# Two-layer graph transformer on one core: the edge of VectorE's loop is moved by 45 instructions, the order of its work kept

## The chip, the cores and the metric

The kernel runs on 1 core of one Trainium2 chip. The metric is the device time of one execution in microseconds (us), as the median of several runs. The engines are TensorE (PE in the profile; its weight loads are PEld), VectorE (DVE), ScalarE (ACT), GpSimd (POOL) and SyncE (SP), which only issues DMAs. Each has an instruction stream of its own and a sequencer that reads it; they meet only at semaphores. In the views a "q" behind an engine's name (DVEq) is its sequencer.

## The reference, cut to what matters

Two attention layers over 128 graphs of 128 nodes with 256 features, 8 heads of 32:

```python
# layer 0
q, k, v = (x @ Wq + bq), (x @ Wk + bk), (x @ Wv + bv)          # heads of 32
attn = softmax(where(adj == 0, -inf, q k^T / sqrt(32)))
x = layernorm((attn @ v) @ Wo + bo + x) * gamma + beta
# layer 1
nx = layernorm(x) * ln1_g + ln1_b
attn = softmax(q k^T / sqrt(32) + where(adj > 0, 0.1 * adj * adj, -inf))
x1 = x + (attn @ v) @ wo + bo
out = x1 + gelu(layernorm(x1) @ w1 + b1) @ w2 + b2             # 256 -> 1024 -> 256
```

All of it is float32. A product of two float32 matrices is made of three on TensorE: each operand is split into a high part and the low rest ("hi" and "lo" in the names), and hi*hi, hi*lo and lo*hi are summed.

## The kernel before

Four graphs make one block of work (G = 4, 512 rows), and there are NB = 32 blocks. The work is one software pipeline over blocks: iteration i does layer 0 of block i (X), layer 1 of blocks i-1 and i-2 (Y) and the feed-forward part of blocks i-3 and i-2. Each engine has its own `body(i)`, in which the order of its steps is written out by hand. Nothing reorders them afterwards: what each step waits for is a semaphore count worked out from `JOBS`, the list of TensorE's jobs with the PSUM bank that each one fills.

`iterate(eng, body, prepare)` runs the body of each engine in three parts. Iterations -1 to 4 are written out instruction by instruction, iterations 5 to 30 are one hardware loop (`eng.Fori(FIRST_FULL, LAST_FULL + 1)`, so 26 passes), and iterations 31 to 34 are written out again. In the loop the counts that a step waits for hang on i, and the sequencer works them out in registers (FUSED_REGOPS and ALU_OP in the views, at the lines of `need`, `filled`, `out_lo` and so on). The loop's own instructions stand at line 223: an ALU_OP that counts i up, the COMPARE_BRANCH back, and the first register operation of the next pass. Each engine has its own loop with its own edge; the engines don't meet there.

The steps of VectorE that matter here:

- `mask_scores(l, b, g, c)`: takes a PSUM bank of scores of graph g and half c of the heads, adds the mask and keeps the row maximum. One event instruction that carries the waits (line 707) and four pairs of a custom instruction and a read of its accumulator (line 710).
- `out_lo(l, b, half)`: the low part of the attention output (line 737, tile `otl`), which frees the bank and which TensorE's `out_proj(l, b, half)` reads.
- `lo("T1", ...)`, `recip`, `residual`, `copy_pt`, `norm_stats`, `norm_rows`, `qk_lo`: low part of a transposed tile (744), reciprocal of the softmax sums (725), residual addition (782), copy of transposed probabilities (730), the layer norm's statistics (795 to 803) and its rows (810), low parts of q and k (759, 763).
- `flipped(...)` only waits.

TensorE's order around the place of the change is `... values(Y, i - 2, 1); flip(X, i, 0, 0); flip(X, i, 0, 1); out_proj(Y, i - 2, 0); out_proj(Y, i - 2, 1); qkv(Y, i - 1, 0); qkv(Y, i - 1, 1); flip(X, i, 1, 0); ... scores(X, i, 3); values(X, i, 0); qkv(Y, i - 1, 4) ...`.

Of the kernel before, what the change touches and what calls it, by code (L numbers as in the profile page):

```python
# [27 lines left out]
X, Y = 0, 1  # L28
# [56 lines left out]
def program(nc, x, xT, adj, w):  # L85
    ctx = ExitStack()
    with ctx:
# [531 lines left out]
        def _(dve):  # L619
# [59 lines left out]
            def mask0(b):  # L679
                if exists(b):  # L680
                    dve.wait_ge(adj0_loaded, 16 * (b + 1))
                    ts(m0[:, :, :], m0[:, :, :].bitcast(I32), 0, BIG, ALU.is_equal, ALU.mult)\
                      .then_inc(mask0_done, 1)
# [14 lines left out]
            def mask_scores(l, b, g, c):  # L698
                if exists(b):
                    at_start = isinstance(b, int) and b == 0 and l == 0 and g == 0  # L700
                    if at_start and c == 0:
                        second_weights()
                    if g == 0 and c == 0:
                        dve.wait_ge((mask0_done, mask1_done)[l], b + 1)
                    m = (m0, m1)[l]
                    src = filled(dve, b, f"S{l}", 2 * g + c)
                    dve.sem_inc(carried, 1)
                    for j in range(HC):
                        h = c * HC + j
                        last = nc.vector.tensor_tensor_reduce(  # L710
                            out=pm[:, g % 2, h, :], in0=src[:, j * N:(j + 1) * N],
                            in1=m[:, g, :], scale=1.0, scalar=3e38, op0=ALU.add, op1=ALU.min,
                            accum_out=nmax[:, g % 2, h:h + 1])
                    last.then_inc(free_of(f"S{l}", 2 * g + c), 1)
                    if at_start and c == 1:
                        third_weights()

            def flipped(l, b, g, c):
                if exists(b):
                    filled(dve, b, f"F{l}", 2 * g + c)  # L720

            def recip(l, b, g):
                if exists(b):
                    dve.wait_ge(exp_done[l], 2 * slot(b, g) + 2)
                    nc.vector.reciprocal(rinv[:, g % 2, :], rsum[:, g % 2, :]).then_inc(rinv_done[l], 1)  # L725

            def copy_pt(l, b, g):
                if exists(b):
                    src = filled(dve, b, f"F{l}", 2 * g + 1)
                    nc.vector.tensor_copy(pt[:, g % 2, HC:H, :], src[:, :].rearrange("p (h q) -> p h q", h=HC))\  # L730
                      .then_inc(free_of(f"F{l}", 2 * g + 1), 1)

            def out_lo(l, b, half):
                if exists(b):
                    dve.wait_ge(ot_hi[l], 2 * b + half + 1)
                    cols_h = slice(2 * half * N, 2 * (half + 1) * N)
                    tt(ot[1][:, :, cols_h], bank_of(f"V{l}", half)[:, :].rearrange("p (c t) -> p c t", c=C),
                       ot[0][:, :, cols_h].bitcast(F32), ALU.subtract).then_inc(free_of(f"V{l}", half), 1)

            def lo(name, b, c):  # L740
                if exists(b):
                    src = bank_of(name, c)
                    dve.wait_ge(act_hi[int(name[1])], C * b + c + 1)
                    tt(act[1][:, c, :], src[:, :], act[0][:, c, :].bitcast(F32),  # L744
                       ALU.subtract).then_inc(free_of(name, c), 1)

            def x_lo(b, c):
                if exists(b):
                    dve.wait_ge(act_hi[0], C * b + c + 1)
                    tt(act[1][:, c, :], xTr[:, c, :], act[0][:, c, :].bitcast(F32), ALU.subtract)\  # L750
                      .then_inc(act_lo0, 1)

            def qk_lo(l, b, n):
                if exists(b):
                    c = n % C
                    src = bank_of(f"QKV{l}", n)
                    dve.wait_ge(qk_hi[l], 4 * b + n + 1)
                    if n < 2:
                        nc.vector.scalar_tensor_tensor(q[l][1][:, c, :], src[:, :], nbq[:, l, c:c + 1],  # L759
                                                       q[l][0][:, c, :].bitcast(F32), ALU.add, ALU.subtract)\  # L760
                          .then_inc(free_of(f"QKV{l}", n), 1)
                    else:
                        nc.vector.scalar_tensor_tensor(hf[:, c, :], src[:, :], bk[:, l, c:c + 1],
                                                       hf[:, c, :], ALU.add, ALU.subtract)\
                          .then_inc(free_of(f"QKV{l}", n), 1)

            def v_out(l, b, j):
                if exists(b):
                    src = filled(dve, b, f"QKV{l}", 4 + j)
                    nc.vector.tensor_copy(v[l][:, 2 * j:2 * j + 2, :],  # L770
                                          src[:, :].rearrange("p (g n) -> p g n", g=2))\
                      .then_inc(free_of(f"QKV{l}", 4 + j), 1)
# [32 lines left out]
            def norm_rows(k, b):  # L805
                src, out = NORMS[k]
                if exists(b):
                    dve.wait_ge(rstd_done[k], b + 1)
                    for g in range(G):
                        last = ts(out[:, g, :], src[:, g, :], mv[:, k, g, 0:1], rstd[:, k, g:g + 1],  # L810
                                  ALU.subtract, ALU.mult)
                    last.then_inc(xhat_done[k], 1)

            def split_h(b, m):
                if exists(b):
                    dve.wait_ge(h_hi, FC * b + m + 1)
                    taken(dve, b, "MLP1", m)
                    tt(hh[1][:, m, :], hf[:, m % 2, :], hh[0][:, m, :].bitcast(F32),  # L818
                       ALU.subtract).then_inc(h_lo[0], 1)

            def body(i):
                qk_lo(Y, i - 2, 3); mask_scores(X, i - 1, 3, 1); v_out(Y, i - 2, 0); v_out(Y, i - 2, 1)
                recip(X, i - 1, 3); lo("T2", i - 3, 0); mask_scores(Y, i - 2, 0, 0); lo("T2", i - 3, 1)
                out_lo(X, i - 1, 0); flipped(X, i - 1, 2, 1); mask_scores(Y, i - 2, 0, 1); copy_pt(X, i - 1, 2)
                copy_pt(X, i - 1, 3); flipped(X, i - 1, 3, 0); mask_scores(Y, i - 2, 1, 0); flipped(X, i - 1, 3, 1)
                mask_scores(Y, i - 2, 1, 1); recip(Y, i - 2, 0); split_h(i - 3, 0); mask0(i); out_lo(X, i - 1, 1)
                split_h(i - 3, 2); split_h(i - 3, 4); split_h(i - 3, 6); x_lo(i, 0); x_lo(i, 1)
                residual("WO0", i - 1, 0); residual("WO0", i - 1, 1); norm_stats(0, i - 1); flipped(Y, i - 2, 0, 0)
                mask_scores(Y, i - 2, 2, 0); recip(Y, i - 2, 1); qk_lo(X, i, 0); norm_rows(0, i - 1); qk_lo(X, i, 1)
                qk_lo(X, i, 2); flipped(Y, i - 2, 0, 1); mask_scores(Y, i - 2, 2, 1); copy_pt(Y, i - 2, 0)  # L830
                qk_lo(X, i, 3); flipped(Y, i - 2, 1, 0); mask_scores(Y, i - 2, 3, 0); recip(Y, i - 2, 2)
                flipped(Y, i - 2, 1, 1); mask_scores(Y, i - 2, 3, 1); v_out(X, i, 0); copy_pt(Y, i - 2, 1)
                residual("MLP2", i - 3, 0); norm_stats(1, i - 1); mask1(i - 1); recip(Y, i - 2, 3)
                flipped(Y, i - 2, 2, 0); mask_scores(X, i, 0, 0); out_lo(Y, i - 2, 0); copy_pt(Y, i - 2, 2)
                flipped(Y, i - 2, 2, 1); mask_scores(X, i, 0, 1); residual("MLP2", i - 3, 1); norm_rows(1, i - 1)
                flipped(Y, i - 2, 3, 0); mask_scores(X, i, 1, 0); recip(X, i, 0); copy_pt(Y, i - 2, 3)
                flipped(Y, i - 2, 3, 1); mask_scores(X, i, 1, 1); lo("T1", i - 1, 0); v_out(X, i, 1)
                flipped(X, i, 0, 0); mask_scores(X, i, 2, 0); out_lo(Y, i - 2, 1); lo("T1", i - 1, 1); recip(X, i, 1)
                flipped(X, i, 0, 1); mask_scores(X, i, 2, 1); residual("WO1", i - 2, 0); residual("WO1", i - 2, 1)
                copy_pt(X, i, 0); norm_stats(2, i - 2); qk_lo(Y, i - 1, 0); copy_pt(X, i, 1); recip(X, i, 2)  # L840
                norm_rows(2, i - 2); qk_lo(Y, i - 1, 1); qk_lo(Y, i - 1, 2); mask_scores(X, i, 3, 0)

            iterate(dve, body, {FIRST: first_weights})

# [127 lines left out]
```

## Time and profile before

| | |
|---|---|
| median of 3 runs | 2228.32 us (2228.02 to 2230.29) |
| profiled execution | 2228.32 us, its span in the trace 2226.4 us |
| PE busy | 2157.5 us (97%) |
| ACT, DVE, POOL busy | 1820.4, 1740.2, 1403.7 us |
| mean granted clock of TensorE | 0.989 |
| VectorE's loop | first branch at 349.5 us, last one at 2018.7 us |

The span counts from the first instruction to the last one; 1.9 us of the execution lie outside it. Busy time of an engine leaves out its sequencer's instructions. A row of the chain names the work that the end of the kernel hung on, in order of time.

### The profile page before, as it was taken

What the parts mean: (1) busy time and instruction counts of PE and PEld (TensorE: products, weight loads), DVE (VectorE), ACT (ScalarE), POOL (GpSimd) and SP (SyncE); (2) the same over time, 40 slices, a digit from 0 to 9 for tenths busy, and PEclk for the clock granted to TensorE, in tenths of its full rate; (3) what the DMA queues carried; (4) which work ended last, traced back from release to release, by engine and by line L of the source; (5) the groups of instructions that cost most, each with busy time, mean ns of one, the idle gap of its engine ahead of it and who ended that gap; (6) DMA issues with size and microseconds to landing.
All of it is one profiled execution on the core that took longest, in us unless ns stands there. A gap on an engine that the chain in (4) does not pass through costs nothing.

```text
span 2226.4 us, 59626 instructions
## 1 busy us (share of the span) xinstructions
PE 2157.5 (97%) x19008; PEld 1896.4 (85%) x19008; DVE 1740.2 (78%) x7045; ACT 1820.4 (82%) x5774; POOL 1403.7 (63%) x1037
## 2 busy tenths in 40 slices
PE   6889999999999999999999999999999999999987
PEld 5678888888888888888888888888888888888876
DVE  5788777888777888777888777888777888777863
ACT  4688889888889888889888889888889888889863
POOL 2566666666667666667666667666667666667652
PEclk7899999999999999999999999999999999999999
DMA  4101101101101101101101101101101101100000
GB/s 130 32 27 39 35 15 39 38 28 38 33 14 38 38 28 38 33 14 37 38 28 38 33 15 37 38 28 38 33 16 36 38 28 38 33 17 26 25 11 20
DMA packets 80766, 72.77 MB, mean 33 GB/s; under 512 B 3008, under 2 KB 72256, under 8 KB 80704
## 3 DMA queue, kind: packets, MB, share of 16 engines
q1 hardware_dynamic: 80704, 71.98, 10.7%
q8 instruction: 34, 0.56, 0.1%
q14 instruction: 28, 0.23, 0.0%
HBM read 55.20 MB, written 16.78 MB: 32 GB/s over the span
## 4 chain that ended last, share of the span: by engine, by line
PE 88%; DVE 6%; issue 2%; ACT 2%; POOL 2%; DMA 0%; SPq 0%; DVEq 0%; POOLq 0%
PE ps L402 62%; PE ps L384 11%; PE ps L371 8%; PE ps L395 4%; PE ps L413 3%; DVE r L810 2%; DVE q1l L759 1%; ACT pm L522 1%; DVE pm L710 0%; DVE xy L810 0%; POOL kp1l L877 0%; POOL kp0l L877 0%; POOL y L916 0%; PE ps L344 0%; DVE pt L730 0%
## 5 line engine op out<-in xcount | busy, mean ns | idle before, releaser
L522 ACT ACTIVATE pm<-pm,nmax 128x128 f32<-128x128 f32 x2048 | 795.0, 391 | 136.2 <-DVE nmax L710 132.2
L869 POOL TENSOR_TENSOR pm<-pm,rinv 128x512 f32<-128x512 f32 x512 | 526.9, 1045 | 404.3 <-DVE rinv L725 403.4
L710 DVE CUSTOM_DVE_ANT_0 pm<-ps,m 128x128 f32<-128x128 f32 x2048 | 464.6, 284 | 116.8 <-PE ps L384 109.3
L522 ACT ACTIVATION_READ_ACCUMULATOR pm<-pm,nmax 128x1 f32 x2048 | 387.7, 189 | 0.0
L384 PE MATMUL ps<-ident,pm 128*128 128x128 f32 x2048 | 300.3, 279 | 13.4 <-POOL pm L869 7.3
L402 PE MATMUL ps<-w2h,hh 128*128 128x256 f32 x1024 | 292.7, 286 | 3.1 <-issue 3.1
L922 POOL TENSOR_TENSOR hl<-hf,hh 128x512 fp32r<-128x512 f32 x128 | 165.4, 1292 | 194.7 <-ACT hf L599 194.7
L402 PE MATMUL ps<-w2l,hh 128*128 128x256 f32 x1024 | 287.0, 280 | 0.0
L402 PE MATMUL ps<-w2h,hl 128*128 128x256 f32 x1024 | 287.0, 280 | 0.0
L384 PEld LDWEIGHTS ps<-ident,pm 128*128 128x128 f32 x2048 | 232.1, 142 | 54.3 <-issue 17.9
L530 ACT ACTIVATE pt<-ps 128x512 f32<-128x512 f32 x256 | 150.9, 590 | 151.1 <-PE ps L384 151.1
L402 PE MATMUL ps<-acth,w1h 128*128 128x512 f32 x512 | 212.5, 415 | 4.0 <-DVE actl L744 3.0
L402 PE MATMUL ps<-actl,w1h 128*128 128x512 f32 x512 | 202.8, 396 | 0.0
L402 PE MATMUL ps<-acth,w1l 128*128 128x512 f32 x512 | 202.5, 396 | 0.0
L730 DVE COPY pt<-ps 128x512 f32<-128x512 f32 x256 | 173.9, 680 | 34.9 <-PE ps L384 34.9
L402 PEld LDWEIGHTS ps<-w2h,hh 128*128 128x128 f32 x1024 | 192.9, 188 | 5.0 <-issue 3.7
L402 PEld LDWEIGHTS ps<-w2l,hh 128*128 128x128 f32 x1024 | 193.0, 189 | 1.2
L402 PEld LDWEIGHTS ps<-w2h,hl 128*128 128x128 f32 x1024 | 192.9, 188 | 0.0
L818 DVE TENSOR_TENSOR hl<-hf,hh 128x512 fp32r<-128x512 f32 x128 | 90.4, 706 | 127.9 <-ACT hf L599 127.9
L593 ACT ACTIVATE hh<-ps,b 128x512 fp32r<-128x512 f32 x256 | 181.8, 710 | 5.2 <-PE ps L402 4.1
L599 ACT ACTIVATE hf<-ps,b 128x512 f32<-128x512 f32 x256 | 182.6, 713 | 0.0
L710 DVE DVE_READ_ACCUMULATOR2_ANT nmax<- 128x1 f32 x2048 | 169.1, 83 | 0.0
(149 smaller groups left out, 6317.5 us busy)
## 6 DMA issues: line engine op xcount, KB each, us to landing
xTr<-in_xT SPq DMA_DIRECT2D x32, 512.0 KB, 3.6
xy<-in_x SPq DMA_DIRECT2D x32, 512.0 KB, 3.9
out<-x SPq DMA_DIRECT2D x32, 512.0 KB, 2.9
m<-in_adj SPq DMA_DIRECT2D x32, 256.0 KB, 2.8
a<-in_adj SPq DMA_DIRECT2D x32, 256.0 KB, 4.2
r<-in_wo SPq DMA_DIRECT2D x2, 256.0 KB, 5.9
x<-in_w SPq DMA_DIRECT2D x1, 512.0 KB, 8.0
v<-in_w SPq DMA_DIRECT2D x1, 512.0 KB, 6.9
```

The lines of the kernel that those rows point to most:

```text
L371: last = mm(outs[c][:, pair_of].rearrange("p (h n) -> p h n", h=2), q[l][hq][rows, k, gs], kp[l][hk][rows, k, :, gs], start=(t == 0), stop ...
L384: last = nc.tensor.transpose(out[:, j * N:(j + 1) * N], pm[:, g % 2, c * HC + j, :], ident[:, :])
L402: last = mm(out, pick(parts[a], c), wpick(wparts[b], c), start=(n == 0), stop=(n == len(terms) - 1))
L522: last = nc.scalar.activation(pm[:, g % 2, h, :], pm[:, g % 2, h, :], ACT.Exp, bias=nmax[:, g % 2, h:h + 1], scale=-1.0, accum_out=rsum[:, ...
L530: nc.scalar.activation(pt[:, g % 2, 0:HC, :], src[:, :].rearrange("p (h q) -> p h q", h=HC), ACT.Copy).then_inc(free_of(f"F{l}", 2 * g), 1)
L593: nc.scalar.activation(hh[0][:, m, :], src[:, :], ACT.Gelu, bias=b1[:, m:m + 1])\
L599: nc.scalar.activation(hf[:, m % 2, :], src[:, :], ACT.Gelu, bias=b1[:, m:m + 1])\
L710: last = nc.vector.tensor_tensor_reduce(out=pm[:, g % 2, h, :], in0=src[:, j * N:(j + 1) * N], in1=m[:, g, :], scale=1.0, scalar=3e38, op0 ...
L730: nc.vector.tensor_copy(pt[:, g % 2, HC:H, :], src[:, :].rearrange("p (h q) -> p h q", h=HC))\
L818: tt(hh[1][:, m, :], hf[:, m % 2, :], hh[0][:, m, :].bitcast(F32), ALU.subtract).then_inc(h_lo[0], 1)
L869: tt(pm[:, g % 2, hs, :], pm[:, g % 2, hs, :], rinv[:, g % 2, hs].rearrange("p (h a) -> p h a", a=1).to_broadcast([P, HC, N]), ALU.mult).t ...
L922: tt(hh[1][:, m, :], hf[:, m % 2, :], hh[0][:, m, :].bitcast(F32), ALU.subtract).then_inc(h_lo[1], 1)
```

## The change

VectorE's body is written from another point. What stood at the end of `body(i)`, from `out_lo(Y, i - 2, 1)` to `mask_scores(X, i, 3, 0)`, now stands at the head of `body(i + 1)`, with every index one less. The sequence of steps that VectorE goes through from the first block to the last is the same as before, step by step; no step is added or dropped. What differs is where one pass of the loop ends and the next begins: before, between `mask_scores(X, i, 3, 0)` and `qk_lo(Y, i - 1, 3)`; now, between `mask_scores(X, i, 2, 0)` and `out_lo(Y, i - 2, 1)`. With it, those steps of iteration 4 move from the written-out part into the loop, and those of iteration 30 from the loop into the part behind it. The other engines are untouched.

```diff
             def body(i):
-                qk_lo(Y, i - 2, 3); mask_scores(X, i - 1, 3, 1); v_out(Y, i - 2, 0); v_out(Y, i - 2, 1)
...
+                out_lo(Y, i - 3, 1); lo("T1", i - 2, 1); recip(X, i - 1, 1); flipped(X, i - 1, 0, 1)
+                mask_scores(X, i - 1, 2, 1); residual("WO1", i - 3, 0); residual("WO1", i - 3, 1)
+                copy_pt(X, i - 1, 0); norm_stats(2, i - 3); qk_lo(Y, i - 2, 0); copy_pt(X, i - 1, 1)
+                recip(X, i - 1, 2); norm_rows(2, i - 3); qk_lo(Y, i - 2, 1); qk_lo(Y, i - 2, 2)
+                mask_scores(X, i - 1, 3, 0); qk_lo(Y, i - 2, 3); mask_scores(X, i - 1, 3, 1); v_out(Y, i - 2, 0)
...
                 flipped(Y, i - 2, 3, 1); mask_scores(X, i, 1, 1); lo("T1", i - 1, 0); v_out(X, i, 1)
-                flipped(X, i, 0, 0); mask_scores(X, i, 2, 0); out_lo(Y, i - 2, 1); lo("T1", i - 1, 1); recip(X, i, 1)
-                flipped(X, i, 0, 1); mask_scores(X, i, 2, 1); residual("WO1", i - 2, 0); residual("WO1", i - 2, 1)
-                copy_pt(X, i, 0); norm_stats(2, i - 2); qk_lo(Y, i - 1, 0); copy_pt(X, i, 1); recip(X, i, 2)
-                norm_rows(2, i - 2); qk_lo(Y, i - 1, 1); qk_lo(Y, i - 1, 2); mask_scores(X, i, 3, 0)
+                flipped(X, i, 0, 0); mask_scores(X, i, 2, 0)
```

## Rows read from the trace of the kernel before

**Rows 1.** Page, part 1: busy us, share of the span, instructions.
```profile
PE 2157.5 (97%) x19008; PEld 1896.4 (85%) x19008; DVE 1740.2 (78%) x7045; ACT 1820.4 (82%) x5774; POOL 1403.7 (63%) x1037
```

**Rows 2.** Windows, one iteration: start:end, length, busy (count) PE PEld DVE ACT POOL, PEclk.
```profile
1200.20:1266.97 66.77, 66.35 (x594) 58.52 (x593) 53.73 (x219) 56.71 (x180) 43.81 (x32) 1.00 0.11 31
```

**Rows 3.** Chain that ended last, part of one iteration; start, length, what.
```profile
1206.38 5.86 PE ps L402 x36
1214.54 0.06 DVE pt L730
...
1217.32 0.67 DVE q1l L759
1218.04 3.19 PE ps L402 x24
```

**Rows 4.** Timeline at the new place: start, length, engine, what, idle before it.
```profile
1206.16 0.29 DVE L710 CUSTOM_DVE_ANT_0 pm<-ps,m 128x128 f32<-128x128 f32 x1 [0.32 <-PE ps L384]
...
1207.01 0.69 DVE L737 TENSOR_TENSOR otl<-ps,oth 128x512 fp32r<-128x512 f32 x1
...
1207.75 0.19 PEld L402 LDWEIGHTS ps<-wo1h,oth 128*128 128x128 f32 x1 [0.17 <-DVE otl L737]
```

**Rows 5.** Lines 735 and 707, VectorE's sequencer, 1205.9 to 1208.4; min/median/max ns, first, last start.
```profile
L735 DVEq ALU_OP  x1: 40/40/40, 1206.6 to 1206.6; - x1
L707 DVEq EVENT_SEMAPHORE  x2: 50/50/50, 1206.0 to 1207.7; - x2
```

**Rows 6.** Line 223 on VectorE, 1210 to 1220: the loop's edge.
```profile
L223 DVEq ALU_OP  x1: 40/40/40, 1217.4 to 1217.4; - x1
L223 DVEq COMPARE_BRANCH  x1: 56/56/56, 1217.5 to 1217.5; - x1
L223 DVEq FUSED_REGOPS  x1: 74/74/74, 1217.8 to 1217.8; - x1
```

**Rows 7.** Timeline of VectorE at the old place.
```profile
1217.24 0.74 DVE L759 SCALAR_TENSOR_TENSOR q1l<-ps,nbq,q1h 128x512 fp32r<-128x512 f32 x1
1217.90 0.73 DVE L763 SCALAR_TENSOR_TENSOR hf<-ps,bk,hf 128x512 f32<-128x512 f32 x1
1218.56 0.27 DVE L710 CUSTOM_DVE_ANT_0 pm<-ps,m 128x128 f32<-128x128 f32 x1
```

**Rows 8.** DMA queues over the whole span, then from 2018.7: packets, MB, share of 16 engines.
```profile
q14 instruction: 28, 0.23, 0.0%
...
q14 instruction: 8, 0.07, 0.1%
```

**Rows 9.** The only queue from 440 to 2020; then the instruction queue in 2030.5 to 2031.3.
```profile
q1 hardware_dynamic: 56688, 50.08, 10.4%
...
q14 instruction: 1, 0.01, 4.0%
```

**Rows 10.** Windows, VectorE's own instructions: one pass, behind the loop, between two loads.
```profile
1217.50:1284.30 66.80, 53.77 (x220) 1.00 0.11 31
2018.70:2028.70 10.00, 9.07 (x42) 1.00 0.09 26
2018.70:2030.70 12.00, 10.95 (x56) 1.00 0.08 23
2030.70:2069.70 39.00, 28.30 (x107) 1.00 0.00 1
```

**Rows 11.** Largest group of VectorE's sequencer instructions in one pass, line 196.
```profile
L196 DVEq ALU_OP  x22: 40/40/45, 1223.2 to 1282.9; - x22
```

**Rows 12.** DMA issues: KB each, median us from issue to landing.
```profile
m<-in_adj SPq DMA_DIRECT2D x32, 256.0 KB, 2.8
par<-in_columns SPq DMA_DIRECT2D x1, 14.0 KB, 3.2
```

**Rows 13.** Timeline, VectorE's `norm_rows` beside GpSimd.
```profile
1215.26 2.06 DVE L810 TENSOR_SCALAR r<-x,mv,rstd 128x256 f32<-128x256 f32 x4
1215.42 1.10 POOL L869 TENSOR_TENSOR pm<-pm,rinv 128x512 f32<-128x512 f32 x1 [1.27 <-DVE rinv L725]
```

More of the change, by code:

```diff
@@ L821, in body @@
             def body(i):
-                qk_lo(Y, i - 2, 3); mask_scores(X, i - 1, 3, 1); v_out(Y, i - 2, 0); v_out(Y, i - 2, 1)
[L823 to L827, printed above, removed]
+                out_lo(Y, i - 3, 1); lo("T1", i - 2, 1); recip(X, i - 1, 1); flipped(X, i - 1, 0, 1)
[3 more added lines that the diff above has]
+                mask_scores(X, i - 1, 3, 0); qk_lo(Y, i - 2, 3); mask_scores(X, i - 1, 3, 1); v_out(Y, i - 2, 0)
+                v_out(Y, i - 2, 1); recip(X, i - 1, 3); lo("T2", i - 3, 0); mask_scores(Y, i - 2, 0, 0)
+                lo("T2", i - 3, 1); out_lo(X, i - 1, 0); flipped(X, i - 1, 2, 1); mask_scores(Y, i - 2, 0, 1)
+                copy_pt(X, i - 1, 2); copy_pt(X, i - 1, 3); flipped(X, i - 1, 3, 0); mask_scores(Y, i - 2, 1, 0)
+                flipped(X, i - 1, 3, 1); mask_scores(Y, i - 2, 1, 1); recip(Y, i - 2, 0); split_h(i - 3, 0); mask0(i)
+                out_lo(X, i - 1, 1); split_h(i - 3, 2); split_h(i - 3, 4); split_h(i - 3, 6); x_lo(i, 0); x_lo(i, 1)
                 residual("WO0", i - 1, 0); residual("WO0", i - 1, 1); norm_stats(0, i - 1); flipped(Y, i - 2, 0, 0)
```

## The prediction

> **What bounds the kernel now.** I read the page first: TensorE is busy in 97% of the span, no other engine in more than 85% [rows 1]. An iteration taken out by a window lasts 66.77 us and TensorE is busy in 66.35 us of it, at the full granted clock [rows 2]. So whatever makes TensorE stand costs its own length, once per iteration, and there is nearly nothing to win from it: 0.42 us times 32 is 13 us. Then the chain that ended last: it is TensorE's matmuls with one detour per iteration through VectorE, from the copy at 1214.54 to `q1l`, which ends just before TensorE goes on at 1218.04 [rows 3]. The place that matters for this change is an earlier touch: TensorE stands 0.17 us at 1207.75 until VectorE's `otl` is written [rows 4]. It is the only cushion there, and it is negative: each nanosecond by which `otl` comes later, TensorE is later. What follows until 1218 hangs on TensorE's own progress (the copy at 1214.54 reads what it transposed), so a delay at 1207 is not made up, it moves the rest of the iteration and the next one with it.
>
> **The change part by part.** The sequence of VectorE's steps stays. So its busy time, its waits and the DMAs stay, and nothing is moved past anything on another queue. Three things can change.
>
> *The edge leaves its old place: worth 0.* There the sequencer counts i at 1217.4, branches at 1217.5 (56 ns) and works at the next pass's registers at 1217.8 (74 ns): 0.35 us from the ALU_OP to that register operation in which it hands nothing to the engine [rows 6]. The engine doesn't notice: at that time it runs `q1l`, `hf` and the four maximum steps, which had been handed over before, end to end (1217.24 + 0.74 lies beyond 1217.90, 1217.90 + 0.73 beyond 1218.56) [rows 7]. Taking away what was covered gives nothing back.
>
> *The edge comes to its new place, which has less cover.* The sequencer is held at the event instruction until 1206.0 (50 ns); then it hands over the eight instructions of `mask_scores` and reaches the register operation of `out_lo` at 1206.6 [rows 5]. `otl` starts at 1207.01, when the engine is free [rows 4]. So the cover is 1207.01 - 1206.63 = 0.4 us. The edge now needs 0.35 us, then the 74 ns register operation, then some 60 ns until the engine starts (that is what lies between the end of a register operation and a start where the engine is idle; an estimate from the 0.4 us that eight hand-overs and the gap took). 1206.6 + 0.35 + 0.07 + 0.06 = 1207.1. The delay of `otl` is about 0.1 us, 0.06 to 0.15. Bounds: 0 if the next pass's register work folds into `out_lo`'s own, and 0.3 if two register operations of 74 ns and a slow hand-over stand in line. Times 26 passes: +2.6 us, 0 to 8.
>
> [...]
> *What such a wait costs.* No row shows it. Below: the packet alone, 4.0% of 16 engines in 0.8 us, is 0.5 us [rows 9]: from the branch at 1206.7, block there at 1207.2, `otl` at 1207.35, 0.35 us late; times 25 is +9. Above: the smallest DMA's 3.2 us from issue to landing [rows 12] makes `otl` 3.0 us late, and 0.5 more if the second block was pushed out as well and is only 13 to 28 instructions away: 3.5 times 25 is +88. I take 2.4 us: a 256 KB DMA, 16 KB on each of 16 engines, lands in 2.8 [rows 12], and a block is 8 KB on one. 1206.7 + 2.4 + 0.13 = 1209.2 against 1207.0: 2.2 us per pass, 25 times 2.2 = 55 us. TensorE's other waits (0.42 - 0.17 us an iteration) could shrink by 0.1 or so; I leave that out.
>
> **Sum.** The profiled execution took 2228.32 us (span 2226.4 and 1.9 outside), the median of the runs is the same 2228.32. 2228.3 + 55 = **2283 us**.
>
> **The rivals.**
> - *Not slower: everything stays held.* Five blocks fit, or nothing is thrown out for a block that is never run. Then only the branch counts: 2228.3 + 2.6 = 2231, 2228 to 2236. For it: the trace shows no limit, four blocks are a lower bound. Against it: a memory with room for exactly what is seen is as good a reading. It decides if the fifth block has a place; nothing else has to happen.
> - *The branch alone, uncovered.* As above, with 0.2 to 0.3 us late per pass, 2234 to 2236. For it: TensorE already waits for this very instruction [rows 4]. Against it: 0.4 us of cover is nearly the whole edge.
> - *Faster by a shifted collision.* `norm_rows` takes 2.06 us for four rows while GpSimd works beside it from 1215.42 [rows 13]; a delay that parts them could give 0.7 us a pass, 18 us, 2210. Against it: both hang on the `recip` before them, and move together.
>
> **How the numbers follow.** Loading on every pass 0.58; everything held and cheap 0.30; held, branch uncovered 0.07; faster 0.05. The likeliest one's own range is 2262 to 2302. The overall range has to reach the held case: 2229 to 2300. A change of 0.2% (4.5 us) is about what a measurement of this kernel can tell from none. Slower by more: 0.58 + 0.07 = 0.65; within: 0.30; faster: 0.05.
>
> **What would show it.** Right: the instruction queue has packets all through 440 to 2020, at least two per pass; between VectorE's COMPARE_BRANCH and its FUSED_REGOPS at line 223 lie some 2.4 us in place of 0.3; TensorE's wait for `otl` grows from 0.17 to about 2.4 us; an iteration lasts 69 us. For the held case: no packets, the 0.3 us gap stays, the wait for `otl` is 0.2 to 0.3, an iteration 66.8 to 66.9. I am wrong about the border if there are no loads although four blocks is the limit, and wrong about the size if the loads are there and the branch waits less than 0.5 or more than 3.5 us. I am wrong about the path if VectorE is late and TensorE isn't.

## The result: 4.1% slower, by code that is loaded on every pass

The changed kernel takes 2320.47 us (median of 4 runs, 2317.72 to 2321.24) against 2228.24 us of the kernel before beside it: a ratio of 1.041, 95% interval 1.039 to 1.043, or 92 us more. The direction and the cause, code loaded again behind every taken branch, were forecast. The size was not: 2283 us, up to 2300, leaves out a second cost that follows from the first.

The page of the changed kernel, part 1, the granted clock of part 2, and the DMA queues of part 3:

```profile
span 2318.9 us, 59678 instructions
PE 2183.8 (94%) x19008; PEld 1918.2 (83%) x19008; DVE 1749.9 (75%) x7045; ACT 1821.3 (79%) x5774; POOL 1403.0 (61%) x1037
...
q14 instruction: 153, 1.25, 0.2%
```

The counts of engine instructions are the same as before on all five rows [rows 1]. Two things are not. TensorE is busy 26.3 us longer with the same 19008 matmuls (2183.8 - 2157.5), and the instruction queue has moved 153 packets in place of 28 [rows 8]: 125 more, five for each of the loop's 25 taken branches. The DMA queues from 440 to 2090 us, where before, from 440 to 2020, there was one queue only [rows 9] (q8 carries TensorE's code, one packet of 16 KB for about 263 of its instructions, counted under "Why the prediction was wrong"):

```profile
q1 hardware_dynamic: 55104, 48.77, 9.6%
q14 instruction: 116, 0.95, 0.2%
q8 instruction: 1, 0.02, 0.0%
```

And in one pass, from a branch of VectorE to the next (1185.6 to 1256.6):

```profile
q14 instruction: 5, 0.04, 0.2%
```

Five loads of 8 KB in each pass, where there were none. What they do to VectorE is in line 223, the loop's edge, on its sequencer (1250 to 1262):

```profile
L223 DVEq ALU_OP  x1: 40/40/40, 1256.7 to 1256.7; - x1
L223 DVEq COMPARE_BRANCH  x1: 68/68/68, 1256.8 to 1256.8; - x1
L223 DVEq FUSED_REGOPS  x1: 74/74/74, 1259.7 to 1259.7; - x1
```

From the end of the branch to the first register operation of the next pass it was 0.22 us at the old place (1217.5 to 1217.8 in [rows 6]); now it is 2.71 to 3.02 us in the 25 taken branches, 2.85 in the median. Little of that is the transfer: the packet of the block starts at 1257.76, 0.9 us behind the branch, and takes 0.55 us. The timeline of VectorE shows the engine running dry behind the branch, then once more a little, where the next block begins:

```profile
1257.11 0.08 DVE L710 DVE_READ_ACCUMULATOR2_ANT nmax<- 128x1 f32 x1
1259.81 0.69 DVE L737 TENSOR_TENSOR otl<-ps,oth 128x512 fp32r<-128x512 f32 x1 [2.62 <-issue]
...
1262.06 0.08 DVE L710 DVE_READ_ACCUMULATOR2_ANT nmax<- 128x1 f32 x1 [0.27 <-issue]
```

```profile
PE ps L402 <- DVE otl L737: 65.6, 26, 2.8
DVE otl L737 <- issue: 64.5, 25, 2.8
```

Before, only the weight load waited there, 0.17 us [rows 4], and TensorE's products had no gap that the waits list. So 65.6 us of the loss are TensorE standing, 2.6 us behind each of the 25 branches. The other 26 us are the longer busy time. The timeline of TensorE behind the stand shows where:

```profile
1260.56 0.39 PE L402 MATMUL ps<-wo1h,oth 128*128 128x256 f32 x1 [2.66 <-DVE otl L737]
1260.78 0.28 PE L402 MATMUL ps<-wo1l,oth 128*128 128x256 f32 x1
...
1262.19 0.63 PE L402 MATMUL ps<-acth,wqkv1h 128*128 128x512 f32 x1
1262.61 0.63 PE L402 MATMUL ps<-actl,wqkv1h 128*128 128x512 f32 x1
...
1265.95 0.39 PE L402 MATMUL ps<-actl,wqkv1h 128*128 128x512 f32 x1
```

The same 512-column product takes 0.63 us, and later again 0.39. The windows name the cause; columns are start:end, length, busy time (and count) of PE, PEld, DVE, ACT and POOL, then the granted clock. The first three rows are of the changed kernel, the last one is a stretch of the loop of the kernel before:

```profile
1262.00:1265.00 3.00, 3.00 (x9) 2.41 (x9) 2.94 (x9) 0.01 (x1) 3.00 (x3) 0.50 0.01 3
1073.83:1143.27 69.44, 66.44 (x600) 58.57 (x596) 54.12 (x219) 56.70 (x181) 43.80 (x33) 1.00 0.10 31
1143.27:1214.20 70.93, 67.93 (x600) 59.88 (x596) 54.12 (x219) 56.70 (x181) 43.78 (x33) 0.98 0.10 30
440.00:2020.00 1580.00, 1569.78 (x14040) 1385.01 (x14040) 1273.98 (x5193) 1339.36 (x4263) 1034.71 (x758) 1.00 0.10 32
```

After the stand TensorE is granted half its clock (0.50) for 3.41 us, but not in every pass: the second and third rows are two passes of the same kernel, one at full clock with 69.44 us, one with a stretch at half and 70.93 us. The clock records hold 16 such stretches behind the 25 taken branches, 54.6 us, which cost half of that: 27.3 us. (The busy time grew by 26.3: at the start and the end of the kernel the half clock cost 24.4 us in place of 26.7, and some 1 us isn't placed.) Before, the clock is full throughout the loop, 1.00 in the last row. The sum closes: 65.6 + 26.3 = 91.9 us, and the span has grown by 92.5.

### The profile page after: what moved, and what is told of

It reads as the page before. It is cut to its first block, busy times and chain, and to the rows that moved or that the text cites. A ratio compares the mean times of both kernels' runs of the same rounds, so it can differ in the third digit from the quotient of the medians.

```text
span 2318.9 us, 59678 instructions
## 1 busy us (share of the span) xinstructions
PE 2183.8 (94%) x19008; PEld 1918.2 (83%) x19008; DVE 1749.9 (75%) x7045; ACT 1821.3 (79%) x5774; POOL 1403.0 (61%) x1037
## 4 chain that ended last, share of the span: by engine, by line
PE 85%; DVE 7%; issue 5%; ACT 2%; POOL 1%; DMA 0%; DVEq 0%; SPq 0%; POOLq 0%
PE ps L402 60%; PE ps L384 10%; PE ps L371 8%; PE ps L395 4%; PE ps L413 3%; DVE r L810 2%; DVE pm L710 1%; DVE otl L737 1%; DVE q1l L759 1%; ACT pm L522 1%; DVE pt L730 0%; DVE stats L795 0%; PE ps L344 0%; DMA m<-in_adj 0%; DVE rinv L725 0%
## 5 line engine op out<-in xcount | busy, mean ns | idle before, releaser
L737 DVE TENSOR_TENSOR otl<-ps,oth 128x512 fp32r<-128x512 f32 x128 | 88.1, 689 | 123.7 <-issue 64.5
```

## The experiments

All were compared with the kernel before, run beside them on the same chip (medians 2230.1 to 2231.2 us). "Padding" is N event instructions at VectorE's very start, where it waits for the first weights anyway. They are meant to move all that follows by N places in its instruction stream, and nothing else; with 14 and 89 of them the time is that of before within 0.3% (below):

```diff
             def first_weights():
+                for _ in range(N):
+                    dve.sem_inc(carried, 1)
                 dve.wait_ge(qkv_loaded[0], 48)
```

The place of the border can be read in the changed kernel: the engine runs dry for the second time (0.27 us, above) ahead of the 15th instruction of the loop, so a block begins there, and 14 instructions of padding should push the loop's beginning to it.

**Fourteen instructions of padding, the changed order.** Expected:

> The changed order with 14 event instructions more at VectorE's start, long before the loop, so that the loop begins 14 instructions later in the stream and, if a block border lies 14 instructions behind its beginning, touches three blocks again. Theory 'code' (the loop of 309 instructions touches four blocks of 128, a fifth is loaded ahead and pushes out the first, and each taken branch waits for a load): no instruction load in the steady part, the branch goes on after 0.3 us, an iteration of 66.8 to 66.9 us, 2228 to 2233 us. Rival 'place' (it is the edge at the new place, without cover, or the changed register work that costs): nothing changes, 2316 to 2324 us.

Measured: 2232.7 us, ratio to before 1.0002 (0.9993 to 1.0012). The 92 us are gone, with the edge of the loop at its new place and all the changed steps kept. The only queue from 440 to 2020 us:

```profile
q1 hardware_dynamic: 56688, 50.08, 10.4%
```

The rival "place" is out. What the edge costs at its new place can now be seen by itself. VectorE's timeline:

```profile
1211.03 0.28 DVE L712 CUSTOM_DVE_ANT_0 pm<-ps,m 128x128 f32<-128x128 f32 x1
1211.24 0.08 DVE L712 DVE_READ_ACCUMULATOR2_ANT nmax<- 128x1 f32 x1
1211.29 0.69 DVE L739 TENSOR_TENSOR otl<-ps,oth 128x512 fp32r<-128x512 f32 x1
```

`otl` starts 0.05 us behind the read of the accumulator; before, they started together at 1207.01. An iteration lasts 66.83 us in place of 66.77.

(`otl` stands at line 739 in the padded kernels, two lines further down; with the statistics instructions, below, it is at 741 and TensorE's products at 403.)

**Thirteen.** Expected:

> The same with 13 event instructions, one less. Theory 'code' with the border where the trace of the changed kernel puts it: only the loop's first instruction is left in the first block. The branch waits for that block (2.8 us), and right behind it for the next one (2.4 us more, nothing to cover it), so VectorE's otl is some 5 us late instead of 2.6 us: 25 times 2.4 us on top of the changed kernel, 2370 to 2400 us. Rival 'place': 2316 to 2324 us. If the border is off by one or more, the time is that of 14 or that of none, and the loads say which.

Measured: 2406.25 us, ratio 1.0778 (1.0760 to 1.0796): one instruction fewer of no effect of its own, and 174 us more. VectorE's timeline and the waits:

```profile
1231.71 0.69 DVE L739 TENSOR_TENSOR otl<-ps,oth 128x512 fp32r<-128x512 f32 x1 [4.70 <-issue]
```
```profile
PE ps L402 <- DVE otl L739: 124.0, 26, 5.3
```

Two waits in a row, one for the block that holds a single instruction of the loop and one for the next. In the trace the two packets start at 1227.58 and 1229.99. So the next block isn't there either when the branch is taken: two packets behind one branch, and five a pass where the forecast had at least two, fit a round in which each block loaded back pushes out the next one needed. In the pass of the changed kernel shown above their packets start at 1257.76, 1260.31, 1262.70, 1294.06 and 1322.74: one behind the branch, one behind the first instruction of the pass, and one each about where VectorE comes to the loop's 15th, 143rd and 271st instruction, 128 apart.

The time came out above the 2400 expected, because that expectation priced the second wait alone. TensorE stands 58.4 us longer than in the changed kernel (124.0 - 65.6), and it is also busy 26.9 us longer (2210.7 - 2183.8): behind stands of up to 5.3 us the clock fell in all 25 passes, in 16 of them for 6.83 us.

**Ninety, and eighty-nine.** Here the loop's end is moved over the border 384 instructions on. Expected of 90:

> The changed order with 90 event instructions ahead: the loop of 309 begins 52 instructions ahead of a block border and ends on the first instruction of a fourth block, which is its branch. Theory 'code': one instruction in a fourth block is enough, loads on every pass. The second block is 52 instructions away, so it comes in time, but the load of the fifth block is asked for right before the branch and may stand ahead of the first block's in the queue: 2300 to 2320 us with one wait of 2.8 us, up to 2390 us with two in a row. If only much code in the fourth block mattered, or if the branch cancels the fifth block's load: 2229 to 2234 us, no loads.

Measured: 2367.97 us, ratio 1.0614 (1.0596 to 1.0631), the upper end. Expected of 89, written with the result of 90 known:

> The changed order with 89 event instructions ahead, one less than in the run with 90, so that the branch is the last instruction of the third block. Theory 'code' with borders every 128 instructions (the one that 13 and 14 showed, 384 further on): three blocks, no loads in the steady part, the time of the run with 14, 2229 to 2234 us. If the engine reads past the branch before it takes it, the fourth block counts as entered: loads on every pass and 2320 to 2368 us. If the borders lie elsewhere than every 128: the same as with 90.

Measured: 2234.05 us, ratio 1.0013 (1.0003 to 1.0023). Again one instruction decides, now at the other end of the loop, and just where blocks of 128 have it: three blocks are 384 instructions, the loop is 309, so it can be moved 384 - 309 = 75 places on from the first padding that fits, 14, to the last one, 89. With 90 only the branch itself lies in the fourth block. (The run with 89 has one packet of the instruction queue before 2020, at 2014.4, behind the loop's end at 2013.3; the loop itself has none.) With 90 the branch waits longer than in the changed kernel. In the trace two packets follow each other, at 1210.12 and 1210.46; which of them is that of the block branched to isn't shown; if it is the second, it takes 0.87 us. Line 223 in one pass of the run with 90:

```profile
L223 DVEq ALU_OP  x1: 40/40/40, 1209.0 to 1209.0; - x1
L223 DVEq COMPARE_BRANCH  x1: 68/68/68, 1209.4 to 1209.4; - x1
L223 DVEq FUSED_REGOPS  x1: 74/74/74, 1213.0 to 1213.0; - x1
```

3.5 us from branch to the next pass in place of 2.85, and 0.4 between the ALU_OP and the branch in place of 0.1. TensorE stands 93.2 us in all, up to 4.1 at a time, and all 25 passes have a stretch at half clock.

**The old order with the loop shifted.** Expected:

> The order of the kernel before, edge at its old place, with 83 event instructions ahead so that its loop of 307 lies in the blocks as the changed kernel's does (14 instructions in the first of four). Theory 'code': five instruction loads per pass as in the changed kernel, and a branch that waits 2.8 us; but VectorE has 1.9 us of work handed over there, and TensorE doesn't wait for VectorE at once, so the price is 0 to 1.5 us per pass, 2230 to 2266 us. Rival 'place': no difference from before, 2228 to 2230 us. If the price of a load didn't hang on the place it would be 2320 us.

Measured: 2260.12 us, ratio 1.0126 (1.0109 to 1.0143). The loads are there, and the branch waits 2.84 us in the median, as in the changed kernel, but the price is 30 us and not 92. VectorE's timeline shows why:

```profile
1234.47 0.74 DVE L761 SCALAR_TENSOR_TENSOR q1l<-ps,nbq,q1h 128x512 fp32r<-128x512 f32 x1
1235.13 0.73 DVE L765 SCALAR_TENSOR_TENSOR hf<-ps,bk,hf 128x512 f32<-128x512 f32 x1
1235.79 0.28 DVE L712 CUSTOM_DVE_ANT_0 pm<-ps,m 128x128 f32<-128x128 f32 x1
...
1237.87 0.75 DVE L765 SCALAR_TENSOR_TENSOR hf<-ps,bk,hf 128x512 f32<-128x512 f32 x1 [1.17 <-issue]
```

The branch is taken at 1234.7, and work handed over before it lasts until 1236.7; of the wait 1.17 us is left. TensorE then stands shorter, in small pieces (0.23 and 0.18 us in the pass shown), and its clock stays full in the whole loop: 67.9 us an iteration. Of the 33.0 us by which the span grew, TensorE is idle in 16.1 and busy in 16.9 (2174.4 in place of 2157.5 us): some of its groups take longer there at full clock, as eight transposes that took 1.15 us and now take 1.40. What stretches them isn't shown. So the place of the edge does matter, as the factor between 30 and 92 us, but only once code is loaded.

**VectorE late without any load.** The kernel before, with n statistics instructions of no use ahead of the same `out_lo` (so they add work to VectorE, and nothing else):

```diff
             def out_lo(l, b, half):
                 if exists(b):
+                    if l == 1 and half == 1:
+                        for k in range(n):
+                            nc.vector.bn_stats(scratch[:, k, :], b2[:, :])
                     dve.wait_ge(ot_hi[l], 2 * b + half + 1)
```

Expected of n = 8:

> The kernel before with eight statistics instructions of 0.33 us each on VectorE, whose result nobody uses, ahead of out_lo(Y, b, 1), so 2.6 us more on VectorE where the changed kernel waits for code; the loop of 315 stays in three blocks. No instruction loads in the steady part. If the 92 us are nothing but otl 2.6 us late and what TensorE's clock does after that stand: 32 times 2.6 us is 84 us, and the half clock (0.5 for 3.41 us in two passes of three, each 1.7 us) another 25 to 35 us: 2330 to 2350 us. If the load itself costs something beyond the delay, or the clock's fall has another cause: 2310 to 2314 us, full clock.

Measured: 2338.34 us, ratio 1.0484 (1.0466 to 1.0501). Waits and page:

```profile
PE ps L403 <- DVE otl L741: 79.5, 33, 2.6
```
```profile
PE 2182.9 (94%) x19008; PEld 1916.6 (82%) x19008; DVE 1825.9 (78%) x7301; ACT 1821.7 (78%) x5774; POOL 1402.8 (60%) x1037
```

79.5 us of standing and 25.4 us of longer busy time, with 15 stretches at half clock between the loop's first branch and its last, and no load from 440 to 2020. A late `otl` is enough for both parts, and in the changed kernel's sum next to nothing is left for the load itself, 0.6 of 92.5 us. Expected of n = 3:

> The kernel before with three statistics instructions on VectorE ahead of out_lo(Y, b, 1) in place of eight, so otl is 1.0 us late. By the delay alone 32 us, 2261 to 2265 us. If TensorE's clock already falls after a stand of 1.2 us as it does after 2.7 us, another 25 to 35 us, 2285 to 2300 us.

Measured: 2258.49 us, ratio 1.0126 (1.0109 to 1.0143). The window of the loop:

```profile
440.00:2020.00 1580.00, 1548.82 (x13771) 1366.09 (x13770) 1274.75 (x5149) 1324.38 (x4195) 1021.92 (x747) 1.00 0.10 31
```

TensorE stood for 28.5 us in all, 0.9 us at a time, and the clock never fell in the loop. That is somewhat below the 2261 to 2265 us expected, as `otl` held TensorE up for 0.9 us and not for 1.0. The delay alone is the price here. Between 0.9 and 2.6 us of standing nothing was tried.

**Two iterations in one pass.** The changed order, 13 passes of 601 instructions; iterations -1 to 4 and 31 to 34 are written out as before:

```diff
-            iterate(dve, body, {FIRST: first_weights})
...
+            with dve.Fori(FIRST_FULL, LAST_FULL + 1, 2) as i:
+                body(i)
+                body(i + 1)
...
```

> The changed order with two iterations written into each pass of VectorE's loop: 13 passes of 601 instructions in place of 26 of 309, beginning at the same place in the stream. More code than four blocks of 128 hold, so it is loaded all the time, but in sequence and ahead of use, and only 12 taken branches are left. Theory 'a taken branch to a block that isn't held costs, loading in sequence doesn't': 12/25 of the 92 us, 2268 to 2280 us, some 10 loads per pass of 134 us. Rival 'each load costs': 2320 us or more.

Measured: 2273.1 us (2265.42 to 2278.7), ratio 1.0183 (1.0158 to 1.0208), 43 us more than before, with 80 loads from 440 to 2020 us. That is 7 per pass of 137.6 us, not some 10. In the waits of that stretch:

```profile
PE ps L402 <- DVE otl L737: 29.2, 11, 2.8
```

Half the branches, half the price. Passes that go on into the second iteration cross borders all the same, and `otl` waits for no code there: it does so 12 times in the whole run, once for each taken branch.

**No loop at all on VectorE.** The kernel before with all 36 iterations written out:

> The kernel before with all 36 iterations of VectorE written out, no loop and no branch, counts as constants in place of registers; 8047 instructions, loaded in sequence. Theory 'code': every block is asked for 25 us ahead and no load is ever waited for, so the time is that of before, 2226 to 2232 us, though the instruction queue moves some 60 blocks. Rival 'loads disturb the other engines or the data DMAs': slower by more than 0.3%, 2235 us or more.

Measured: 2229.97 us, ratio 1.0002 (0.9993 to 1.0012), with 46 loads in the same stretch:

```profile
q14 instruction: 46, 0.38, 0.1%
```

Loads in sequence cost nothing that can be measured here (the interval ends at 0.12%): VectorE's idle time under "issue" is 1.1 us in the whole run. Nor do they disturb the rest: TensorE, ScalarE and GpSimd are busy for 2158.1, 1821.7 and 1404.0 us, 0.6, 1.3 and 0.3 us more than before, and the data DMAs of the stretch land 2.8 to 4.1 us behind their issue in the median, as before, one kind of the five 0.1 us later.

## Why the prediction was wrong

- **What bounds the kernel, and where it hangs on VectorE: right.** The stand at `otl` is where the time went, 65.6 us, and nothing later in the iteration made it up.
- **The old edge was covered: right, as far as the sum of both edges shows.** 89 and 14 instructions of padding, which leave only the move of the edge, give no gain. What the old edge alone was worth wasn't measured apart.
- **The new edge alone: right, at the low side.** An iteration is 0.06 us longer with 14 instructions of padding and 0.02 with 89, in place of 0.1; 26 passes of 0.06 are 1.6 us in place of 2.6.
- **The loop's place in the blocks: right.** Three blocks before, four after, 14 instructions of the loop in the first of them (13 to 28 were given), and five don't fit. The loop is 309 instructions long after the change, not 307 as taken, so 39 of them lie in the fourth block (23 to 38 were given). What was only the likelier of two readings of the trace is shown by 13 against 14 and by 89 against 90. That the branch waits for its block is in the changed kernel's line 223, 2.71 to 3.02 us against 0.22. That a fifth block has no place was a condition of the forecast that no row of before shows; the runs do, with no load in the steady loop where it touches three blocks (before, and the changed order with 14 of padding) and five a pass where it touches four (the changed kernel).
- **What was said of the queues and of loading ahead: right.** With all iterations written out, VectorE starts 5877 instructions from q14's packet at 456.52 to the one at 2020.63, 46 packets, so 127.8 a packet, and is idle under "issue" for 1.1 us in the whole run: the blocks come one by one, ahead of use. q14 serves other engines too: behind the loop of the kernel before, three packets, at 2071.62, 2075.03 and 2120.66, stand beside VectorE's own (2030.66, 2069.73, 2097.75, 2148.10, 2223.04). ScalarE starts 126 instructions from the second of the three to the third (124 in the run with all iterations written out). The first is neither engine's: 12 of VectorE's instructions lie between it and a load of VectorE's, 14 of ScalarE's between it and one of ScalarE's. TensorE's code comes over q8, 34 packets before and after: behind the loop of the kernel before TensorE starts 2371 instructions, 1147 matmuls with their weight loads and its sequencer's, in the nine gaps from q8's packet at 2049.21 to the one at 2182.55, 263 a packet.
- **How many loads: five per pass, not two.** The forecast said "at least two". Its upper bound had the second block pushed out too, and that is what happens; at 14 instructions' distance it costs VectorE 0.27 us and TensorE next to nothing (its idle time grew by 66.2 us, 65.6 of them the stand at `otl`), at one instruction's distance (13 of padding) a whole second load.
- **What a wait costs: the step that failed, by two terms of the sum.** The first was mis-sized: I took 2.4 us for a load from the landing of a 256 KB DMA and made `otl` 2.2 us late; the branch waits 2.85 us and `otl` came 2.58 late (64.5 / 25). That is 10 us of the 37 that were missing. The second was not in the sum: I carried TensorE's stand into the next work one for one, at the full clock of [rows 2]. After a stand of 2.6 us the granted clock was 0.50 for 3.41 us in 16 passes, and TensorE was busy 26 us longer. Neither the value nor the range had a place for it, though the upper bound of the load's own cost (+88 us) would by itself have come to 2316; I cut the range at 2300, and the likeliest case's own 2262 to 2302 wasn't worked out from the bounds of +9 and +88.

The trace of before had a hint of the second term: its mean granted clock was 0.989, and its stretches at half clock lay where TensorE was less busy, at the start (up to 123.8 us) and the end (from 2188.9). I didn't ask what a stand of several microseconds in the loop would bring.

## What to carry to other kernels

The edge of VectorE's loop cost 0.06 us a pass here while the loop's code and the block loaded ahead of it were held (14 instructions of padding); beyond that, each taken branch waited 2.85 us in the median, and a single instruction decided (13 against 14, 90 against 89). Count the instructions of the pass, see by the packets of the instruction queue in the steady part whether it fits, and if it doesn't, move the loop in the stream (2232.7 us here in place of 2320.5), write more iterations into a pass (2273.1), or put the edge where the engine has work in hand (2260.1). When a stall of the bounding engine is priced, ask as well what its clock does afterwards: here that was two fifths on top of the stall (26.3 us on 65.6).

## What the runs showed of the hardware that was not expected

- The loads fit four blocks of VectorE's code being held, of 8 KB (0.23 MB in 28 packets) or 128 instructions each (127.8 a packet in the run with all iterations written out), where entering one asks for the next: in the changed kernel the packets of a pass start about where VectorE comes to the loop's 15th, 143rd and 271st instruction. The loop that touched three blocks had no load from 440 to 2020 us (before, and with 14 instructions of padding); the one that touched four had five in the pass of the changed kernel shown, and with 90 instructions of padding, where only its branch lies in the fourth, 109 came from 440 to 2020 us. That each block loaded back pushes out the next one needed is the reading of two packets behind one branch, at 1227.58 and 1229.99 with 13 of padding.
- A wait of that kind appeared as "issue" in the waits of the engine (64.5 us in 25 times ahead of `otl`), and as the gap between COMPARE_BRANCH and the first register operation at the loop's line (2.85 us in the median in place of 0.22); no semaphore and no DMA of the program shows it.
- Written out completely, VectorE's 8050 instructions ran as fast as the loop that fits (ratio 1.0002).
- A stand of 2.6 us halved TensorE's granted clock for 3.41 us behind 16 of the changed kernel's 25 taken branches, and 15 times in the loop with eight statistics instructions, which loads no code. Stands of up to 4.1 and 5.3 us (90 and 13 instructions of padding) did so in all 25 passes, in 4 and 16 of them for 6.83 us, and stands of 0.9 us (three statistics instructions) never in the loop. Why it is two passes of three and not all at 2.6 us was not settled.
- Of the 2.85 us that a branch waits for its block, the block's packet took 0.55.
